# Value products two units behind the exponentials in a fused attention kernel

**Profile.** One profiled execution on the slowest core, in us unless ns is written; L12 is line 12 of the kernel. 1 busy time (PEld: TensorE's weight loads), 2 busy tenths in 40 slices (PEclk: granted clock), 3 DMA queues, 4 the chain that ended last, 5 costly groups with the idle time before them and its releaser, 6 DMA issues.

```text
span 1094.7 us, 20665 instructions
## 1 busy us (share of the span) xinstructions
PE 921.3 (84%) x7233; PEld 451.0 (41%) x7233; DVE 863.5 (79%) x1849; ACT 705.4 (64%) x1351; POOL 576.1 (53%) x711
## 2 busy tenths in 40 slices
PE   1699999899999999824999987799899898999663
PEld 0122333232323233223887764345455454454342
DVE  5788888788888898343778988778989888688595
ACT  1288887778787787702777762466676676667631
POOL 1424364758585543553214475768788786321154
PEclk9999999899999999856999998698999999998887
DMA  7464462627272722402778774313124223110011
GB/s 206 102 181 143 139 190 82 179 111 208 103 218 82 222 78 107 143 19 88 238 242 266 226 222 116 87 35 93 56 47 101 65 47 73 53 32 2 1 30 48
DMA packets 86928, 128.15 MB, mean 117 GB/s; under 512 B 12324, under 2 KB 59684, under 8 KB 85796
## 3 DMA queue, kind: packets, MB, share of 16 engines
q1 hardware_dynamic: 82728, 118.42, 37.3%
q0 software_dynamic: 4096, 8.40, 2.8%
HBM read 64.13 MB, written 62.13 MB: 115 GB/s over the span
## 4 chain that ended last, share of the span: by engine, by line
PE 32%; DVE 12%; POOL 4%; ACT 3%; issue 2%; DMA 1%; SPq 1%; POOLq 0%; ACTq 0%; DVEq 0%
PE PS L567 5%; PE PV L513 5%; DVE MX L757 4%; PE PS L1245 4%; PE PS L1247 4%; PE PS L1246 4%; PE PS L529 2%; DVE stat L252 1%; PE PM L459 1%; DVE YM L281 1%; PE PS L543 1%; ACT arena L690 1%; PE PV L1286 1%; PE PV L1256 1%; PE PM L501 1%
## 5 line engine op out<-in xcount | busy, mean ns | idle before, releaser
L757 DVE TENSOR_REDUCE MX<-PS 128x2 f32<-128x1024 f32 (+2 forms) x448 | 505.5, 1140 | 108.2 <-PE PS L567 54.6
L690 ACT ACTIVATE arena<-PS 128x512 f32<-128x512 f32 (+1 forms) x896 | 459.1, 566 | 150.6 <-PE PS L533 68.2
L567 PE MATMUL PS<-ops 48*128 48x512 bf16 (+3 forms) x1024 | 288.6, 357 | 34.9 <-DVE MX L757 19.2
L513 PE MATMUL PV<-arena,VO 128*32 128x512 f32 (+3 forms) x2048 | 240.4, 542 | 1.2 <-ACT arena L690 1.2
L533 PE MATMUL PS<-ops 50*128 50x512 bf16 x512 | 167.6, 390 | 15.9 <-ACT arena L690 8.9
L567 PEld LDWEIGHTS PS<-ops 48*128 48x128 bf16 x1024 | 72.0, 95 | 229.2 <-issue 160.3
L529 PE MATMUL PS<-ops 50*128 50x512 bf16 (+1 forms) x384 | 122.7, 365 | 15.2 <-DMA ops<-MT 8.5
L273 POOL TENSOR_TENSOR ve<-mv,eps 128x4 f32<-128x4 f32 x56 | 15.4, 275 | 201.5 <-DVE mv L261 201.3
L1368 DVE TENSOR_TENSOR HL<-H,HH 128x512 fp32r<-128x512 f32 x92 | 70.5, 766 | 20.9 <-ACT HH L1312 19.3
L1345 POOL TENSOR_TENSOR ZL<-ZF,ZH 128x512 fp32r<-128x512 f32 x23 | 30.1, 1310 | 86.2 <-ACT ZH L1326 82.5
L1121 POOL DMA_INDIRECT grouped_rows<-ZB,SLOT x64 | 63.2, 987 | 19.5 <-issue 18.0
(11 more groups left out here) (180 smaller groups left out, 1713.9 us busy)
## 6 DMA issues: line engine op xcount, KB each, us to landing
WB<-expert_weights SPq DMA_DIRECT2D x46, 512.0 KB, 5.1
grouped_rows<-RT SPq DMA_DIRECT2D x80, 256.0 KB, 2.8
ops<-scratch_q SPq DMA_DIRECT2D x64, 192.0 KB, 5.1
expert_weights<-WST SPq DMA_DIRECT2D x8, 1024.0 KB, 7.3
scratch_q<-SPL SPq DMA_DIRECT2D x16, 384.0 KB, 2.6
ops<-scratch_k SPq DMA_DIRECT2D x32, 192.0 KB, 4.2
ZTK<-grouped_rows SPq DMA_DIRECT2D x23, 256.0 KB, 4.4
grouped_rows<-YOUT SPq DMA_DIRECT2D x23, 256.0 KB, 4.7
```

What stands on the lines that cost most here:

```text
L513: m = pe.matmul(PV[32 * j:32 * j + 32, q0(t):T], VO[:, b % 2, t, kv, :], P[:, u % 4, j, q0(t):T], start=(t == 0), stop=(t == NT - 1))
L567: m = pe.matmul(bank[:, at:at + keys(i)], QO[r, b % 2, h // 2, i * 128:(i + 1) * 128], KO[r, b % 2, keys_at(h), 0:keys(i)], start=at == 0, ...
L690: nc.scalar.activation(dst, src, ACT.Exp).then_inc(S["p_ready"], 1)
L757: nc.vector.tensor_reduce(mx, src, AX.X, ALU.max).then_inc(S["a_free"], 1)
```

**Starting point.**

| | before |
|---|---|
| time, median of 3 runs (lowest to highest) | 1100.65 us (1096.03 to 1101.78) |
| time of the profiled execution | 1096.47 us |
| span in the profile | 1094.7 us |
| TensorE (PE) busy | 921.3 us (84%) |
| VectorE (DVE) busy | 863.5 us (79%) |
| ScalarE (ACT) busy | 705.4 us (64%) |
| GpSimd (POOL) busy | 576.1 us (53%) |
| 150 to 250 us (first attention): PE, DVE, ACT busy | 93.00, 84.72, 77.45 us |
| 800 to 900 us (second attention): PE, DVE, ACT busy | 92.81, 89.09, 69.15 us |

**Task.**

```python
x = x + ln(attention_1(ln(x)))     # 16 heads of 8, softmax over all 512 keys
x = x + ln(experts(ln(x)))         # top 2 of 8 experts, gelu, 512 hidden
x = x + ln(attention_2(ln(x)))     # rope, 16 query heads on 4 key heads, causal mask
x = x + ln(channel_mix(ln(x)))     # shifted mix, squared relu, sigmoid gate
```

**Modification.** The value products of unit u - 2, in place of u - 1, are issued in unit u. The drain of a group follows: from the first unit of the next group to its second. In the causal plan the last group's transposes `oT3` move from unit 0 to unit 1, and `m1`, which was there, to unit 2.

```diff
-CAUSAL_MISC = {0: ("oT3", "finish"), 1: ("m1", "attend"), 3: ("xoT", "finish"), 4: ("out", "finish"),
+CAUSAL_MISC = {1: ("oT3", "finish"), 2: ("m1", "attend"), 3: ("xoT", "finish"), 4: ("out", "finish"),
                5: ("m2", "attend"), 6: ("oT0", "attend"), 7: ("v", "prepare"), 8: ("xT", "project"),
                9: ("m3", "attend"), 10: ("oT1", "attend"), 11: ("q", "project"), 12: ("k", "project"),
                13: ("m0", "prepare"), 14: ("oT2", "attend")}
...
-                        if half == 0 and "attend" in st and u > 0:
-                            values(b, u - 1)
-                        if half == 0 and "finish" in st and u == 0:
-                            values(b - 1, UNITS - 1)
+                        if half == 0 and "attend" in st and u > 1:
+                            values(b, u - 2)
+                        if half == 0 and "finish" in st and u < 2:
+                            values(b - 1, UNITS - 2 + u)
...
-                        if half == 0 and "attend" in st and t == 0 and g > 0:
+                        if half == 0 and "attend" in st and t == 1 and g > 0:
                             first = b == 0 and g == 1
                             drain_group(b, g - 1, None if first else
                                         misc_count(b, place(b, "oT3" if g == 1 else f"oT{g - 2}")))
-                        if half == 0 and "finish" in st and u == 0:
+                        if half == 0 and "finish" in st and u == 1:
                             drain_group(b - 1, NG - 1, misc_count(b, -1))
```

**Forecast.** The prediction took TensorE as the engine with least room (busy 921.3 of 1094.7 us); eight causal steps at 0.8 to 1.3 us, partly absorbed, made 5 to 9 us, taken as 6.5 us: 1107 us, range 1096 to 1118.

**After the run.** The edit cost 2.5% of the run time.

| | before | after |
|---|---|---|
| time, median (lowest to highest) | 1101.22 us (1096.03 to 1102.49), 4 runs | 1126.62 us (1124.52 to 1128.79), 4 runs |
| ratio, with its 95% interval | | 1.0253 (1.0204 to 1.0303) |
| span in the profile | 1094.7 us | 1122.7 us |
| TensorE busy | 921.3 us | 945.9 us |

What follows compares the result with a forecast made beforehand.

Steps and rivals of the forecast that it cites:

- A later value product saves no wait: Value products: all 2048 lost only 1.2 us to the exponentials, so issuing them later takes away no real wait.
- The first attention stays as it is: First attention: its plan is unchanged, so its time should not change.
- m1 goes one unit back, and its DMAs come too late for the scores of unit 4: Causal attention: m1, with 0.3 us to spare before, would land about 1.0 us after TensorE needs it.
- That costs 0.8 to 1.3 us a step and 5 to 9 us in all: Late m1 over eight causal steps: 0.8 to 1.3 us each, partly absorbed, 5 to 9 us; 6.5 us taken.
- slack elsewhere: Causal steps: part of the 0.8 to 1.3 us a step would be absorbed; no separate size given.
- TensorE is the engine with the least room: Where the change acts, TensorE limits the kernel: busy 921.3 of the 1094.7 us span.
- The later drain may add a few tenths: Drain of a group, now beside a shorter half unit: may add a few tenths of a us.
- The strongest way to the other side: Causal units: widest products fill TensorE's waits, returning 1.5 us a step; kernel near 1089 us; faster by over 0.5%: 0.12.

**Why the prediction was wrong.**

The prediction was 1107 us, between 1096 and 1118; 1126.62 us was measured. The direction was right, the size was not. The main cause of the slowdown is that m1, the transposes of the second head group's maxima, now runs late, so that in each step of the causal attention (one sequence) the transposed scores of unit 4, the second group's first, wait for m1's DMAs: about 13 of the 25 us. The prediction priced that at half, and it left out falls of TensorE's clock that cost about 8 us.

- *A later value product saves no wait.* Right: the value products' waits for the exponentials were 1.2 us in 1094.7, and the transposed scores ahead of them had waited for the same data (all but the last exponential for the first scores of a unit, every one for the second).
- *The first attention stays as it is.* Right: its last exponentials end at 464.6 us before and 463.4 us after.
- *m1 goes one unit back, and its DMAs come too late for the scores of unit 4.* Right, and the main cause of the slowdown. With m1 alone put ahead again, half a unit earlier than it had been, the kernel took 1113.08 us in place of 1126.62, 13.5 us less. With TensorE's clock held up in both by products that nobody reads, it took 1105.35 in place of 1118.31, 13.0 us less. With only the places of m1 and of the last group's transposes changed, and the value products where they were, it took 1122.20 us, against 1098.98 for the kernel before beside it.
- *That costs 0.8 to 1.3 us a step and 5 to 9 us in all.* This step failed: the term was mis-sized, it measured 13 us. From m1's start to unit 4's scores the path takes 976.93 - 973.46 = 3.47 us in a full-clock step, as the trace before had told (start 870.91, landing put at 874.39). Unit 4 follows unit 3's first transposed scores by 3.15 us in place of 1.91, 1.24 us more, which was foreseen. What was overlooked is m1's start: it was put right behind unit 2's value products, but m1 shares a bank with the last group's transposes ahead of it, and VectorE divides those only behind unit 2's row maximum. m1 waited 0.52 us for that; before, it had already waited 0.29 us for the same division, so the link could be seen in its rows. 1.24 + 0.52 = 1.76 us, and that step gained 1.76 us with m1 ahead (38.82 to 37.06). With the clock held, causal steps 1 to 6 had 5.7 us of waits for the maxima's DMAs and 4.1 us for the division; with m1 ahead as well, 0.5 us of the first were left, and the six steps were 12.4 us shorter. So hardly anything was absorbed by slack elsewhere, on which the prediction had counted.
- *TensorE is the engine with the least room.* By its busy time it is, but at the start of a causal step it waits: in one step 0.54 us for DMAs, 0.32 us for ScalarE and then 1.25 us for VectorE's row maximum. The change took the transposes of the last group away from the last of these waits, which had been 0.65 us. The prediction counted no cost for that.
- *The granted clock* stood in no term, and this is the second step that failed. It was 1.00 in four of causal steps 1 to 6 before and fell below that in five of six after. Six idle 512-column products a step, in the waits around unit 0, brought it back to 1.00 in all of them and the kernel from 1126.62 to 1118.31 us, and with m1 ahead from 1113.08 to 1105.35: a second cost of some 8 us, net of the idle work itself. The kernel before has falls too, 10 us at half clock in steps 1 to 6 in place of 34 after, and the idle work took away all of them; as it was not tried in the kernel before, part of the 8 us may not be the change's. The Trainium skill, in "TensorE: Matmul & The Clock Gate", "A second HAM failure mode: psum-queue depth-cycling", says of a kernel measured there that frequent short idle times between groups of matmuls made the clock swing between its two levels; the trace agrees: no wait of TensorE in these steps was longer than 1.5 us, and the clock fell. Which wait brings a fall on is not shown: in the same step of the kernel before, the waits at the three places were 1.00, 0.53 and 0.65 us, no less in sum, and the clock stayed at 1.00.
- *The later drain may add a few tenths.* Too small at one place, the end of the last step: there the last group's transposes start 7.71 us after the last exponentials begin, in place of 2.81, as the drain now stands behind other work of ScalarE.

The strongest way to the other side, wide products filling waits for 1.5 us a step, did not come: the one causal step that was at full clock both before and with m1 put ahead again took 40.60 us there, against 39.80 before.

So the 25 us (2.5%) are 13 for m1's path (1.0%), about 8 for the clock (0.7 to 0.9%), and a rest. With m1 ahead and the clock held, the kernel is still 0.6% above the one before, 7 us (the one before took 1097.49 us beside it, and 1101.22 beside the change). In its trace, steps 1 to 6 are 3.9 us longer in all, the idle work counted in, and what follows the last exponentials, where the late drain is, 1.3 us (3.7 with the change alone). How the rest divides between the late drain, the transposes in unit 1 and the idle work was not tried.

**What to carry to other kernels.**

Before a small item is moved in a static schedule, follow what hangs on it to its consumer, and what it queues behind: here a 0.39 us transpose had 0.3 us to spare before unit 4, over a copy and a DMA, and one unit later it also stood behind another engine's division. A sum of waits by releaser can stay almost the same while a wait moves to a worse place; the chain in order of time shows it. When work leaves a stretch where TensorE already waits, look at the granted clock of that stretch before and after: the loss may be in the clock, and not in any row of waits. And look at the last step by itself: an item that is a unit later there can meet other work that no earlier step has.

**What was not expected of the hardware.**

More work made the kernel faster: six products of 128x512 a step that nobody reads took 8 us off, at 1.00 granted clock in place of 0.89 to 0.96 in steps 1 to 5. The half clock came after stretches in which TensorE had no long stop: in the step that starts at 877.11 us it had waited 0.54 and 0.32 us and was in a wait of 1.25 us when its clock fell to half, for 6.8 us.

The small loads took what they had taken before the change: 974.49 to 976.93, 2.44 us from issue to the consumer's start, two DMAs of one group. The Trainium skill, in "DMA: Bandwidth & Descriptors", "Anatomy of one DMA — SWDGE (gpsimd) path", states a fixed cost of about 2.0 us for a DMA issued by GpSimd, independent of size. These are issued by SyncE, another path, and their 2.44 us hold the issue of both, 1.28 us.
